# Adding a filter's skip term with VectorE in PSUM, and another order of the first tables

**Profile.** The page is one execution under the profiler, slowest core; times in us unless marked ns, Lnnn a source line. Parts: engine busy times, 40 slices in busy tenths (PEclk is TensorE's granted clock), DMA queues, the critical chain, the costliest instruction groups (busy, mean ns, idle before and its releaser), DMA issues.

```text
span 627.1 us, 10771 instructions
## 1 busy us (share of the span) xinstructions
PE 597.9 (95%) x3795; PEld 498.6 (80%) x3795; DVE 523.8 (84%) x899; ACT 155.4 (25%) x304; POOL 208.8 (33%) x117
## 2 busy tenths in 40 slices
PE   0599999999999999999999999999999999999996
PEld 0488888888888888888888888888888888888884
DVE  7885987989788997899879897889978998787875
ACT  4122421233122422214212331224222142122010
POOL 3350226123541226332262235422263322222334
PEclk9989999999999999999999999999999999999999
DMA  6467647788776777887677798777778876686943
GB/s 214 152 234 270 253 154 283 292 319 333 275 295 262 262 288 299 334 302 268 266 265 282 299 332 308 268 261 267 282 295 332 309 272 263 224 316 240 383 143 134
DMA packets 35941, 169.80 MB, mean 271 GB/s; under 512 B 5843, under 2 KB 6867, under 8 KB 23763
## 3 DMA queue, kind: packets, MB, share of 16 engines
q1 hardware_dynamic: 35922, 169.56, 71.8%
HBM read 135.40 MB, written 34.14 MB: 270 GB/s over the span
## 4 chain that ended last, share of the span: by engine, by line
PE 93%; DVE 5%; POOL 1%; issue 0%; DMA 0%; ACT 0%; DVEq 0%
PE y L930 68%; PE bank_t L944 9%; PE bias_p L987 5%; PE bias_p L989 5%; PE bank_s L896 2%; PE bank_s L974 2%; PE bank_t L953 1%; PE bank_t L963 1%; DVE cx L512 1%; DVE cx L506 1%; DVE cx L509 0%; DVE zs L794 0%; POOL ph L315 0%; DMA md<-in_modes 0%; DVE ph L529 0%
## 5 line engine op out<-in xcount | busy, mean ns | idle before, releaser
L930 PE MATMUL y<-u_hi,toe 128*128 128x512 f32 (+3 forms) x1536 | 414.3, 346 | 1.5 <-DMA toe<-filters 1.5
L930 PEld LDWEIGHTS y<-u_hi,toe 128*128 128x128 f32 x1536 | 271.3, 190 | 25.3 <-DMA toe<-filters 2.4
L331 POOL TENSOR_TENSOR zs<-zs,xs 128x1024 f32<-128x1024 f32 x62 | 149.5, 2412 | 385.4 <-DVE zs L738 375.1
L930 PE MATMUL y<-u_lo,toe 128*128 128x512 f32 (+3 forms) x768 | 266.1, 355 | 0.0
L930 PEld LDWEIGHTS y<-u_lo,toe 128*128 128x128 f32 x768 | 145.4, 189 | 16.5
L680 DVE TENSOR_TENSOR zs<-y,mask 128x512 f32<-128x512 f32 x128 | 87.9, 687 | 77.1 <-PE y L930 76.4
L738 DVE TENSOR_TENSOR zs<-zs,bias_p 128x1024 f32<-128x1024 f32 x62 | 75.4, 1216 | 1.1
L670 DVE TENSOR_TENSOR u_lo<-us,u_hi 128x2048 fp32r<-128x2048 f32 x32 | 75.6, 2363 | 0.0
L729 DVE TENSOR_TENSOR zs<-zs,bank_s 128x1024 f32<-128x1024 f32 x62 | 74.9, 1209 | 0.5 <-PE bank_s L974 0.5
L715 DVE TENSOR_TENSOR weight<-kept,rsum 128x256 f32<-128x256 f32 x31 | 73.7, 2376 | 1.1
L458 ACT ACTIVATE escore<-token,neg_max 128x64 f32<-128x64 f32 x62 | 21.1, 341 | 196.9 <-DVE neg_max L698 196.9
(11 more groups left out here) (127 smaller groups left out, 406.4 us busy)
## 6 DMA issues: line engine op xcount, KB each, us to landing
toe<-filters SPq DMA_DIRECT2D x63, 1024.0 KB, 7.4
us<-in_x_rev SPq DMA_DIRECT2D x32, 1024.0 KB, 13.8
xs<-in_x SPq DMA_DIRECT2D x32, 1024.0 KB, 12.0
out_dram<-zs SPq DMA_DIRECT2D x31, 1024.0 KB, 10.3
out_dram<-zs SPq DMA_DIRECT2D x2, 512.0 KB, 2.7
ebt<-in_expert_bias SPq DMA_DIRECT2D x1, 512.0 KB, 5.3
filters<-k_parts SPq DMA_DIRECT2D x32, 16.0 KB, 1.5
toe<-filters SPq DMA_DIRECT2D x1, 512.0 KB, 5.4
```

What stands on the lines that cost most here:

```text
L331: nc.gpsimd.tensor_tensor(zs[k % 4][:, cs, :, :], zs[k % 4][:, cs, :, :], xs[k % 2][:, cs, :, :], ALU.add).then_inc(final, 1)
L930: ins = nc.tensor.matmul(y[j][:, lo:hi, :], toe[slot][:, part, d * P:(d + 1) * P], u[:, lo - d:hi - d, j, :], start=(n == 0), stop=(n == l ...
```

**Starting point.**

- time, median of 3 runs: 628.03 us (627.97 to 628.07)
- the profiled execution's own time: 628.96 us
- its span: 627.1 us
- TensorE matmul busy: 597.9 us, 95%
- VectorE busy: 523.8 us, 84%
- ScalarE busy: 155.4 us, 25%
- GpSimd busy: 208.8 us, 33%
- mean granted TensorE clock: 0.992
- chain of waits, TensorE's share: 93%

**Reference program.**

```python
# K: one filter of L = 1024 steps for each of H = 64 channels
P = dtA[:, :, None] * arange(L)
K = 2.0 * einsum('hn,hnl->hl', Ct, exp(P)).real
y = irfft(rfft(u, 2L) * rfft(K, 2L), 2L)[..., :L] + u * D[:, None]   # D: the skip
h = y * (arange(L) < length)                                        # [128, 64, 1024]
scores = softmax(h @ router_weight.T + router_bias)                   # 64 experts
w_dense = top-8 of scores, the other entries 0
out = x + h * w_dense.sum(-1) + w_dense @ expert_bias
```

**Change tried.** From the third group on TensorE no longer adds the skip: VectorE adds D to the first value of both channels' filters in PSUM, behind the mask of the second channel's first half, and ScalarE's rounding waits for that. The phases of channels 0 and 1 are made by VectorE instead of GpSimd. GpSimd makes the phases of channels 2 and 3 as soon as the tables of channels 0 and 1 are done, no longer after the first filter's low part, and those of channels 4 to 7 after VectorE has reduced those of 2 and 3. The second filter is rounded before the sines of channels 4 to 7, and its low part is taken between their reductions.

```diff
 # GpSimd
-            phases(0, 0, 2, head_pool[0])
-
-            pool.wait_ge(k_lo_ready, 1)
-            phases(0, 2, 4, head_pool[1])
+            pool.wait_ge(head_dve[0], 10)
+            phases(0, 2, 4, head_pool)
+            pool.wait_ge(head_dve[1], 5)
             phases(0, 4, HB)
 # ScalarE
             def round_filter(g):
-                act.wait_ge(filter_mm, g + 1)
+                if isinstance(g, int) and g < 2:
+                    act.wait_ge(filter_mm, g + 1)
+                else:
+                    act.wait_ge(k_skipped, g - 1)
...
+            round_filter(1)
             sines(0, 4)
-            round_filter(1)
 # VectorE
+            def first_phases(o, turns, behind=0):
+                tt(o[:, 0:2, :], turns[:, 0:2].unsqueeze(2).broadcast_to([P, 2, NJ]),
+                   st[:, :].unsqueeze(1).broadcast_to([P, 2, NJ]), ALU.mult, behind)
+
             tt(c[8], turn_hi[:, :], turn_lo[:, :], ALU.add, behind=1)
             stt(c[18], two_k, -1.0, c[18], ALU.add, ALU.add, behind=1)
-            ts(c[7], c[8], ROUND, ROUND, ALU.add, ALU.subtract)
+            first_phases(ph, turn_hi, behind=1)
+            ts(c[7], c[8], ROUND, ROUND, ALU.add, ALU.subtract, behind=1)
+            tt(ph[:, 0:2, :], ph[:, 0:2, :], off[:, :].unsqueeze(1).broadcast_to([P, 2, NJ]), ALU.add, behind=1)
             tt(c[9], c[8], c[7], ALU.subtract)
             dve.sem_inc(const_hi, 1)
+            first_phases(ph_lo, turn_lo)
...
+            def add_skip(g):
+                dve.wait_ge(filter_mm, g + 1)
+                first = filter_p.rearrange("a (j i) -> a j i", j=2)[0:1, :, 0]
+                nc.vector.tensor_tensor(first, first, dsk[0:1, bass.ts(g, 2)], ALU.add).then_inc(k_skipped, 1)
...
             make_tables(0, 2, 4, *head[1])
-            reduce_phases(0, 4, HB, *steady, steps=(0, 1, 2, 3, 4))
+            reduce_phases(0, 4, HB, *steady, steps=(0, 1))
+            split_filter(1)
+            reduce_phases(0, 4, HB, *steady, steps=(2, 3, 4))
...
                 if there(g + 1):
-                    split_filter(g + 1)
+                    if not (isinstance(g, int) and g == 0):
+                        split_filter(g + 1)
...
                 masked(g, it, k, 1, 0)
+                if there(g + 2):
+                    add_skip(g + 2)
 # TensorE
-                    nc.tensor.matmul(filter_p[:, j * NI:(j + 1) * NI], tab_w[:, hb, :], tab_v[:, hb, :],
-                                     start=True, stop=False)
-                    ins = nc.tensor.matmul(filter_p[:, j * NI:j * NI + 1], ident[:, 0:NA],
-                                           dsk[:, bass.ts(2 * g + j, 1)], start=False, stop=True)
+                    early = isinstance(g, int) and g < 2
+                    ins = nc.tensor.matmul(filter_p[:, j * NI:(j + 1) * NI], tab_w[:, hb, :], tab_v[:, hb, :],
+                                           start=True, stop=not early)
+                    if early:
+                        ins = nc.tensor.matmul(filter_p[:, j * NI:j * NI + 1], ident[:, 0:NA],
+                                               dsk[:, 2 * g + j:2 * g + j + 1], start=False, stop=True)
```

More of the change, by code:

```diff
@@ L169, in build @@
         turns_ready = sem("turns_ready")
-        head_pool = [sem(f"head_pool{i}") for i in range(2)]
+        head_pool = sem("head_pool")
         head_dve = [sem(f"head_dve{i}") for i in range(2)]
@@ L179, in build @@
         filter_mm = sem("filter_mm")
+        k_skipped = sem("k_skipped")
         k_hi_ready = sem("k_hi_ready")
@@ L514, in _ @@
             steady = (tab_pool, tab_dve, tab_act)
-            head = [(head_pool[i], head_dve[i], head_act[i]) for i in range(2)]
+            head = [(const_step, head_dve[0], head_act[0]), (head_pool, head_dve[1], head_act[1])]
             def reduce_phases(nb, c0, c1, from_pool, done, from_act, steps):
@@ L521, in reduce_phases @@
                     if n == 0:
-                        dve.wait_ge(from_pool, 3 * nb + 3)
+                        dve.wait_ge(from_pool, steps_done[0] if from_pool is const_step else 3 * nb + 3)
                     else:
@@ L627, in _ @@
             dve.sem_inc(turns_ready, 1)
+            dve.wait_ge(steps_loaded, 48)
+            def first_phases(o, turns, behind=0):
+                tt(o[:, 0:2, :], turns[:, 0:2].unsqueeze(2).broadcast_to([P, 2, NJ]),
+                   st[:, :].unsqueeze(1).broadcast_to([P, 2, NJ]), ALU.mult, behind)
             tt(c[8], turn_hi[:, :], turn_lo[:, :], ALU.add, behind=1)
             stt(c[18], two_k, -1.0, c[18], ALU.add, ALU.add, behind=1)
-            ts(c[7], c[8], ROUND, ROUND, ALU.add, ALU.subtract)
+            first_phases(ph, turn_hi, behind=1)
+            ts(c[7], c[8], ROUND, ROUND, ALU.add, ALU.subtract, behind=1)
+            tt(ph[:, 0:2, :], ph[:, 0:2, :], off[:, :].unsqueeze(1).broadcast_to([P, 2, NJ]), ALU.add, behind=1)
             tt(c[9], c[8], c[7], ALU.subtract)
             dve.sem_inc(const_hi, 1)
+            first_phases(ph_lo, turn_lo)
             dve.wait_ge(quotient_step, 9)
```

**Effect.** New time over old: 0.9941, so faster.

The changed kernel takes 624.51 us (median of 4, 624.49 to 624.58) beside 628.05 us (627.97 to 628.98): ratio 0.9941, 95% interval 0.9923 to 0.9958. It is 3.5 us faster, where 8.1 us were forecast, and lies 0.3 us above the top of the range. The two profiled executions stand further apart, 628.96 and 624.58 us with spans of 627.1 and 622.8. The low clock of the earlier trace rows is not in every execution of the kernel before: 5.9 us at 0.51 take 0.005 from the mean granted clock of the span, so an execution with a mean of 0.998 has no room for it. Its executions beside the experiments took 627.2 to 631.3 us; those with a mean clock of 0.992, as in the profiled one, took 628.6 to 629.2 us, and those with 0.998 took 627.3 to 627.9 us.

A forecast was written before the change was run, and what follows sets the result against it. The prediction took TensorE, 95% busy, to bound the kernel. Its terms gave 628.0 - 1.6 - 2.9 - 0.2 - 3.6 = 619.7 us; it predicted 619.9 us, 8 in 10 between 616.8 and 624.2.

The forecast's parts named there:

- The low clock: At the start, behind TensorE's idle time: clock of 0.51 for 5.9 us returns to full, up to 2.9 us gained.
- The skip products: Steady part, TensorE: two products of about 0.06 us each leave 30 groups, 3.6 us gained, 1.8 to 6 possible.
- The start as a whole: TensorE's start, before the steady part: table wait, clock and first filter gain 1.6, 2.9 and 0.2 us, counted as 4.7 us.
- The wait for the second row's table: TensorE's start, before the table product at 30.88 us: table 2 to 3 us earlier, idle time gone, 1.6 us gained.
- The first filter: Start, VectorE: three products of about 0.3 us added, operations beside GpSimd get shorter; counted as 0.2 us.
- The way to a slower time: Steady groups: VectorE's late addition delays ScalarE, TensorE waits 0.3 us in each of 30 groups; about 635 us, slower 0.05.

**Why the prediction was right in direction and too large.**

The main cause: about 1.6 us of the 3.5 us gained come from the steady part, where TensorE no longer makes the skip products, and about 1.9 us from the start, where the second row's table no longer holds TensorE so long and the low clock stays away. With the skip put back on TensorE the kernel took 626.26 us, which parts the two. The forecast of 8.1 us (its terms add up to 8.3) took every microsecond that TensorE saves as one that the kernel saves. Of the 4.6 us that are missing, 2.0 are the skip products, 1.15 a new wait for VectorE's last mask that the forecast put at nothing, and 0.64 the part of the wait for the table that stayed. The rest, about 0.8, goes with the low clock: the forecast took it from one profiled execution, and by their times and mean clocks not all executions of the kernel before have it in full; the medians differ by 3.5 us, the two profiled executions by 4.4.

1. **The skip products.** Forecast 0.12 us in each of 30 groups, 3.6 us; measured 0.052 us, 1.6 us. The failing step took the distance between the starts of the products as what their removal frees. The filter's stretch shrank only from 0.41 to 0.33 us, and the convolution behind it grew by 0.025 us. This is the largest miss of a single term, 2.0 us. With the skip added nowhere at all, groups were as long (18.206 us apart, 18.209 with VectorE's addition) and the time 624.44 us, so VectorE's addition gave nothing back.

2. **The start as a whole.** The forecast counted 4.7 us for it, all of TensorE's lead as time of the kernel; the failing step is that it asked only what TensorE waits for now. TensorE was indeed 3.96 us ahead when it came to the third group's filter (36.98 us instead of 40.94), but the first group's logits, the router's products, came only 2.84 us earlier. They need VectorE's last mask, and VectorE, in order, first made two reductions that waited for GpSimd's phases of the next eight channels (34.30 to 42.07 us). In the kernel before these reductions were done at 45.6 us and the mask takes 0.69 us, so that this chain would have been done about 1.9 us before TensorE came to the logits at 48.15 us; nothing on the path showed it. The change brought the chain itself forward by 0.9 us, so about 2.8 us was all that the start could gain. With that mask taken ahead of the reductions the wait of 1.15 us vanished and the kernel took 623.32 us, 1.2 us less.

3. **The wait for the second row's table.** Forecast to vanish (1.6 us); it went from 1.61 to 0.64 us. The table came 1.09 us earlier, not 2 to 3. GpSimd's first product for this row did fall from 2.49 to 0.51 us, but its phases of channels 4 to 7 now ran beside VectorE's length masks, which took 3.54 us instead of 1.66. With GpSimd held back until the masks were done they took 1.66 us again, but then three of the table's products took up to 0.93 us instead of 0.19, and the time stayed (623.38 beside 623.32 us). The Trainium skill, "SBUF — State Buffer", section "Who interferes with whom", says that a VectorE instruction with two inputs in SBUF reads the second one through an interface that it shares with GpSimd, and that the shared pair of ports is an exclusive lock. The trace agrees: the three products each ended 0.05 to 0.06 us behind the GpSimd operation beside them (of 0.82 to 0.99 us).

4. **The low clock.** The forecast that it would stay away held: 1.00 instead of 0.51 in the stretch of 31.5 to 37.4 us, and a mean of 0.997 to 0.999 over the span in all four executions of the changed kernel. Its size was right for TensorE, too: from the second row's table product to the third group's filter it took 7.19 us instead of 10.06, 2.87 us less. But the kernel did not get that in full, because of the mask's wait. And that the low clock comes from the one idle time of 1.61 us is not shown. With that time filled by products in the kernel before, the clock stayed at 1.00 in the traced execution, where TensorE was ready for the logits 2.2 us earlier and then waited 0.54 us for VectorE's mask; with 1.46 us of it put back into the changed kernel it stayed at 1.00 in the traced execution too. Since the kernel before itself does not fall to the low clock in every execution, one trace of each does not settle it. The kernel before also has idle times of 0.89 and 0.59 us ahead of that one; which of the three are needed stays open.

5. **The first filter.** Forecast 0.2 us earlier. From turn_lo, the last value made ahead of the moved phases, to the first table product it took 7.52 us, before 7.57: 0.05 us. VectorE's operations did get shorter without GpSimd (0.22 us instead of 0.57), and the three added products took that up.

6. **The way to a slower time**, VectorE's late addition holding ScalarE and then TensorE in the steady loop, did not appear: between the first group's logits and the last group TensorE has no wait in the trace of the changed kernel.

**What to carry to other kernels.**

When the first engine of a chain is to be sped up at the start, look for the wait that is not there yet: work out when the next engine's in-order queue would release the same instruction, for that date caps the gain: here 1.15 us of 3.96 were lost to it. Small products can be worth less than their own spacing (0.12 us a group here): the distance between the long ones around them shrank by 0.08 us, and the group by 0.052. An engine moved from beside one operation lands beside another; follow it there before counting the gain.

**What the runs showed of the hardware that was not expected.**

- Beside GpSimd's phases VectorE's 128x32 products took 0.75 to 0.93 us instead of 0.18 to 0.19, and eight 128x128 masks 3.54 us instead of 1.66. Delaying GpSimd chose which of the two paid; the second row's table was done at about 29.8 us either way.
- Taking two one-column products out of a filter shortened its stretch by 0.08 us and lengthened the convolution behind it by 0.025 us, in all five kernels without them alike (4.81 us, against 4.78 to 4.79 in the three with them).
- In one traced execution an idle time of 1.46 us, with one of 0.75 us ahead of it, left the granted clock at 1.00; in another, idle times of 0.89, 0.59 and 1.61 us, one after the other, were followed by 0.51 for 5.9 us. The same kernel does not fall to the low clock in every execution, so the idle times alone do not settle it.
